# Flamingo block on one core: first transposes moved between the weight products, last group handled batch by batch

**Profiler page.** One profiled execution on the slowest core, in us unless ns is written; L12 is line 12 of the kernel. 1 busy time (PEld: TensorE's weight loads), 2 busy tenths in 40 slices (PEclk: granted clock), 3 DMA queues, 4 the chain that ended last, 5 costly groups with the idle time before them and its releaser, 6 DMA issues.

```text
span 81.3 us, 1571 instructions
## 1 busy us (share of the span) xinstructions
PE 69.5 (85%) x524; PEld 65.2 (80%) x524; DVE 55.1 (68%) x162; ACT 36.5 (45%) x98; POOL 54.9 (68%) x102
## 2 busy tenths in 40 slices
PE   2999899979999999999999999999999898905000
PEld 2998797967899999999999999999999797704000
DVE  2394823995369589939957962894697468972980
ACT  0052538736476519436751943585094436020000
POOL 6006557503898508889999998999998995149900
PEclk9999999999999999999999999999999999998555
DMA  1999999960000000030003003000300300300051
GB/s 16 274 371 353 349 347 348 348 186 0 0 4 0 0 0 8 0 133 0 0 23 110 8 0 129 0 0 0 129 8 0 129 0 0 129 0 0 0 194 65
DMA packets 7713, 7.44 MB, mean 92 GB/s; under 512 B 791, under 2 KB 7450, under 8 KB 7706
## 3 DMA queue, kind: packets, MB, share of 16 engines
q1 hardware_dynamic: 7376, 7.34, 28.0%
q10 hardware_dynamic: 330, 0.01, 0.2%
HBM read 5.25 MB, written 2.10 MB: 90 GB/s over the span
## 4 chain that ended last, share of the span: by engine, by line
PE 73%; DVE 14%; ACT 5%; issue 2%; POOL 2%; POOLq 0%; DVEq 0%; ACTq 0%
PE ps_K L514 16%; PE ps_Z L514 13%; PE ps_S L578 8%; PE ps_O L597 8%; PE ps_F L514 7%; PE ps_x1T L616 6%; PE ps_cT L509 4%; PE ps_xT L509 4%; PE ps_x1T L509 4%; ACT K_sb L205 2%; PE ps_S L586 2%; DVE cT_lo L372 2%; DVE out_sb L425 2%; DVE f_last L422 1%; DVE f_scaled L417 1%
## 5 line engine op out<-in xcount | busy, mean ns | idle before, releaser
L397 DVE SCALAR_TENSOR_TENSOR x_sb<-ps_O,recip_p,xb_sb 128x256 f32<-128x256 f32 x16 | 7.0, 479 | 10.4 <-PE ps_O L597 10.3
L314 POOL TENSOR_TENSOR f_biased<-f_scaled,bi_g 128x256 f32<-128x256 f32 x14 | 10.0, 735 | 3.8 <-DVE f_scaled L405 3.7
L308 POOL TENSOR_TENSOR xb_sb<-x_sb,bo_g 128x256 f32<-128x256 f32 x16 | 11.4, 733 | 0.5 <-ACT bo_g L241 0.5
L514 PE MATMUL ps_F<-wT,x1T_hi 128*128 128x256 f32 x32 | 8.6, 303 | 2.4 <-DVE f_scaled L405 2.3
L195 ACT CAST cT_hi<-ps_cT 128x512 fp32r<-128x512 f32 x8 | 4.7, 586 | 13.3 <-PE ps_cT L509 13.2
L296 POOL TENSOR_SCALAR xn<-x_sb,rstd_x,off_x 128x256 f32<-128x256 f32 x16 | 9.8, 621 | 0.5
L514 PE MATMUL ps_K<-cT_hi,wqk_hi 128*128 128x256 f32 x32 | 9.3, 290 | 0.9 <-DVE cT_lo L372 0.9
L514 PE MATMUL ps_Z<-woT_hi,cT_hi 128*128 128x256 f32 x32 | 9.7, 304 | 0.0
L514 PE MATMUL ps_K<-cT_hi,wqk_lo 128*128 128x256 f32 x32 | 9.0, 282 | 0.0
L514 PE MATMUL ps_K<-cT_lo,wqk_hi 128*128 128x256 f32 x32 | 9.0, 281 | 0.0
L514 PE MATMUL ps_Z<-woT_lo,cT_hi 128*128 128x256 f32 x32 | 9.0, 280 | 0.0
(11 more groups left out here) (102 smaller groups left out, 195.0 us busy)
## 6 DMA issues: line engine op xcount, KB each, us to landing
x_sb<-in_x_dram SPq DMA_DIRECT2D x8, 256.0 KB, 5.9
ctx_sb<-in_ctx_dram SPq DMA_DIRECT2D x8, 256.0 KB, 6.1
out_dram<-out_sb SPq DMA_DIRECT2D x7, 256.0 KB, 2.1
wq_sb<-in_L_xattn_Wq_dram SPq DMA_DIRECT2D x1, 256.0 KB, 3.1
wk_sb<-in_L_xattn_Wk_dram SPq DMA_DIRECT2D x1, 256.0 KB, 3.4
wo_sb<-in_L_xattn_Wo_dram SPq DMA_DIRECT2D x1, 256.0 KB, 4.5
w_sb<-in_L_ffn_weights_dram SPq DMA_DIRECT2D x1, 256.0 KB, 4.9
out_dram<-out_sb SPq DMA_DIRECT2D x2, 128.0 KB, 1.9
```

Source lines behind the costliest of these rows:

```text
L308: nc.gpsimd.tensor_tensor(xb_sb[:, r], x_sb[:, r], bo_g[:], ALU.add).then_inc(xb_done, 1)
L314: nc.gpsimd.tensor_tensor(f_biased[:, r], f_scaled[:, r], bi_g[:], ALU.add).then_inc(f_biased_done, 1)
L397: nc.vector.scalar_tensor_tensor(out=x1_sb[:, r], in0=ps_O[:, b], scalar=recip_p[:, r:r + 1], in1=xb_sb[:, r], op0=ALU.mult, op1=ALU.add). ...
L514: last = nc.tensor.matmul(dst, lhsT, rhs, start=(n == 0), stop=(n == len(pairs) - 1))
```

**Starting point.**

| what | value |
| --- | --- |
| median of three runs | 83.87 us |
| the profiled execution's own time | 83.47 us |
| its span | 81.3 us |
| TensorE busy (PE) | 69.5 us, 85% |
| VectorE busy (DVE) | 55.1 us, 68% |
| GpSimd busy (POOL) | 54.9 us, 68% |
| ScalarE busy (ACT) | 36.5 us, 45% |
| chain that ended last | PE 73%, DVE 14%, ACT 5% |

**Reference program.**

```python
# 16 batches, 128 queries, 128 keys, width 256, one head, float32
Q = layernorm(x) @ Wq.T + bq
K = ctx @ Wk.T + bk
p = softmax(where(mask, -inf, Q @ K.T))
x = x + tanh(g_xattn) * ((p @ ctx) @ Wo.T + bo)
w = (weights >= 0) * 2 - 1
y = clip(layernorm(x) @ w.T * scale + bias, -100, 100)
return x + tanh(g_ffn) * y
```

**Change tried.** At the start TensorE transposes the first ctx between the two folded products, and the first x ahead of `project_K(0)` instead of in its middle. ScalarE and VectorE evict and split this ctx in the matching order. In the loop, VectorE splits the next ctx (`split_cT(i + 1)`) ahead of the work on the FFN weights, which exists in iteration 0 alone. For group 7 the attention, the residual, the transposes, their two evictions and the FFN product go batch by batch, each batch with a PSUM bank of its own (banks that are free by then), so `last_group` and the FFN product wait for one batch, and no longer for group 6's `f_scaled`.

```diff
@@ -69,6 +69,9 @@
 
         ps_wqk = [k_bank[:, 0:D], z_bank[:, 0:D]]
         ps_woT = by_chunk(f_bank)
+
+        ps_O_last, ps_F_last = [o_bank[:, 0:D], k_bank[:, 0:D]], [z_bank[:, 0:D], s_bank[:, 0:D]]
+        ps_x1T_last = [t[:, 0:D].rearrange("p (c q) -> p c q", c=DC) for t in (xT_bank, cT_bank)]
 
         x_sb, ctx_sb = sb("x_sb", [P, B, D]), sb("ctx_sb", [P, B, D])
         xb_sb, x1_sb, out_sb = sb("xb_sb", [P, B, D]), sb("x1_sb", [P, B, D]), sb("out_sb", [P, B, D])
@@ -143,6 +146,8 @@
             sem(n) for n in ("cT_hi_done", "cT_lo_done", "xT_done", "K_done", "Z_done", "PT_done"))
         nmax_done, p_done, recip_done, xb_done, x1_done, x1T_hi_done, x1T_lo_done = (
             sem(n) for n in ("nmax_done", "p_done", "recip_done", "xb_done", "x1_done", "x1T_hi_done", "x1T_lo_done"))
+        O_last_prod, x1T_last_prod, F_last_prod, x1T_hi_last_done, x1T_lo_last_done = (
+            sem(n) for n in ("O_last_prod", "x1T_last_prod", "F_last_prod", "x1T_hi_last_done", "x1T_lo_last_done"))
         f_scaled_done, f_biased_done, f_clip_done, f_last_done, out_done, out_p_done, out_last_done = (
             sem(n) for n in ("f_scaled_done", "f_biased_done", "f_clip_done", "f_last_done", "out_done", "out_p_done",
                              "out_last_done"))
@@ -227,7 +232,8 @@
             for c in range(DC):
                 act.wait_ge(ps_wqk_ready, c + 1)
                 nc.scalar.copy(wqk_hi[:, c], ps_wqk[c]).then_inc(wqk_hi_ready, 1)
-            evict_cT_hi(0)
+                if c == 0:
+                    evict_cT_hi(0)
             act.wait_ge(ps_kbias_ready, 1)
             nc.scalar.copy(kbias[:], s_bank[:, 0:DC]).then_inc(kbias_ready, 1)
             act.wait_ge(ps_gate_ready, 1)
@@ -259,7 +265,9 @@
             evict_Z(G - 1)
             evict_PT(G - 1)
             evict_x1T_hi(G - 2)
-            evict_x1T_hi(G - 1)
+            for b in range(GB):
+                act.wait_ge(x1T_last_prod, b + 1)
+                nc.scalar.copy(x1T_hi[:, (G - 1) % 2, :, b * P:(b + 1) * P], ps_x1T_last[b]).then_inc(x1T_hi_last_done, 1)
 
         @block.gpsimd
         def _(pool):
@@ -409,12 +417,23 @@
                 dve.wait_ge(f_clip_done, g + 1)
                 nc.vector.tensor_tensor(out_sb[:, rows(g)], f_clip[:, g % 2], x1_sb[:, rows(g)], ALU.add).then_inc(out_done, 1)
 
+            def residual_last():
+                dve.wait_ge(p_done, GB * G)
+                nc.vector.reciprocal(recip_p[:, rows(G - 1)], psum_p[:, rows(G - 1)]).then_inc(recip_done, 1)
+                dve.wait_ge(recip_done, G)
+                dve.wait_ge(xb_done, GB * G)
+                for b in range(GB):
+                    r = (G - 1) * GB + b
+                    dve.wait_ge(O_last_prod, b + 1)
+                    nc.vector.scalar_tensor_tensor(out=x1_sb[:, r], in0=ps_O_last[b], scalar=recip_p[:, r:r + 1],
+                                                   in1=xb_sb[:, r], op0=ALU.mult, op1=ALU.add).then_inc(x1_done, 1)
+
             def last_group():
                 dve.wait_ge(rstd_1_done, G)
-                dve.wait_ge(F_prod, G)
                 for b in range(GB):
                     r = (G - 1) * GB + b
-                    nc.vector.scalar_tensor_tensor(out=f_scaled[:, r], in0=ps_F[:, b], scalar=rstd_1[:, r:r + 1],
+                    dve.wait_ge(F_last_prod, b + 1)
+                    nc.vector.scalar_tensor_tensor(out=f_scaled[:, r], in0=ps_F_last[b], scalar=rstd_1[:, r:r + 1],
                                                    in1=sc_g[:], op0=ALU.mult, op1=ALU.mult).then_inc(f_scaled_done, 1)
                     dve.wait_ge(f_scaled_done, r + 1)
                     nc.vector.tensor_tensor(f_biased[:, r], f_scaled[:, r], bi_g[:], ALU.add).then_inc(f_last_done, 1)
@@ -450,8 +469,8 @@
             for b in range(GB):
                 nc.vector.tensor_scalar(mask_blk[0:B, b, b:b + P], mask_u8[:], MASKED, place[0:B, b:b + 1], ALU.mult, ALU.mult
                                         ).then_inc(mask_ready, 1)
+            split_cT(0)
             split_wqk(1)
-            split_cT(0)
             stats_x(1)
             dve.wait_ge(woT_hi_ready, 1)
             nc.vector.scalar_tensor_tensor(out=woT_lo[:], in0=ps_woT, scalar=tanh_g[:, 0:1], in1=woT_hi[:].bitcast(F32),
@@ -468,13 +487,12 @@
                 max_of_scores(i)
                 if i >= 2:
                     scale_ffn_out(i - 2)
+                split_cT(i + 1)
                 if i == 0:
                     dve.wait_ge(w_loaded, 16)
                     nc.vector.tensor_scalar(w_sign2[:], w_sb[:], 0.0, 2.0, ALU.is_ge, ALU.mult).then_inc(sign2_done, 1)
                     dve.wait_ge(sign2_done, 1)
                     nc.vector.tensor_reduce(w_sum[:], w_sign2[:], AX.X, ALU.add).then_inc(w_sum_done, 1)
-                split_cT(i + 1)
-                if i == 0:
                     dve.wait_ge(w_sum_done, 1)
                     nc.vector.tensor_scalar(w_mean[:], w_sum[:], 1.0 / D, None, ALU.mult).then_inc(w_mean_done, 1)
                     dve.wait_ge(w_mean_done, 1)
@@ -494,9 +512,13 @@
             stats_x1(G - 2)
             final(G - 3)
             split_x1T(G - 2)
-            residual(G - 1)
+            residual_last()
             stats_x1(G - 1)
-            split_x1T(G - 1)
+            for b in range(GB):
+                dve.wait_ge(x1T_hi_last_done, b + 1)
+                at = (slice(None), (G - 1) % 2, slice(None), slice(b * P, (b + 1) * P))
+                nc.vector.tensor_tensor(x1T_lo[at], ps_x1T_last[b], x1T_hi[at].bitcast(F32), ALU.subtract
+                                        ).then_inc(x1T_lo_last_done, 1)
             scale_ffn_out(G - 2)
             last_group()
 
@@ -534,7 +556,7 @@
                     pe.wait_ge(wT_ready, 1)
                 transposes(ps_x1T, x1_sb[:, rows(g)]).then_inc(x1T_prod, 1)
 
-            def project_K(g, between=None):
+            def project_K(g):
                 pe.wait_ge(cT_lo_done, g + 1)
                 if g >= 1:
                     pe.wait_ge(K_done, DC * g)
@@ -546,8 +568,6 @@
                         w_hi, w_lo = (w[:, c, m * P:(m + 1) * P] for w in (wqk_hi, wqk_lo))
                         pairs += [(w_hi, cT_hi[:, g % 2, c]), (w_hi, cT_lo[:, g % 2, c]), (w_lo, cT_hi[:, g % 2, c])]
                     last = accumulate(ps_K[:, m], pairs)
-                    if between and m == 0:
-                        between()
                 last.then_inc(K_prod, 1)
 
             def project_Z(g):
@@ -619,14 +639,16 @@
             for m in range(DC):
                 accumulate(ps_wqk[m], [(wk_sb[:, e, m * P:(m + 1) * P], wq2[:, e]) for e in range(DC)]
                            ).then_inc(ps_wqk_ready, 1)
-            transpose_ctx(0)
+                if m == 0:
+                    transpose_ctx(0)
             pe.wait_ge(bk_loaded, 16)
             for m in range(DC):
                 last = accumulate(s_bank[:, m:m + 1], [(wq2[:, e, m * P:(m + 1) * P], bk_col[:, e:e + 1]) for e in range(DC)])
             last.then_inc(ps_kbias_ready, 1)
             pe.wait_ge(gate_loaded, 32)
             nc.tensor.matmul(o_bank[:, 0:2], ones_1[:], gate_row[:], start=True, stop=True).then_inc(ps_gate_ready, 1)
-            project_K(0, between=lambda: transpose_x(0))
+            transpose_x(0)
+            project_K(0)
             pe.wait_ge(wo_loaded, 16)
             transposes(ps_woT, wo_sb).then_inc(ps_woT_ready, 1)
             pe.wait_ge(rows_loaded, 48)
@@ -655,10 +677,25 @@
             project_Z(G - 1)
             transpose_p(G - 1)
             transpose_x1(G - 2)
-            attend(G - 1)
+            pe.wait_ge(PT_done, G)
+            pe.wait_ge(Z_done, G)
+            pe.wait_ge(x1_done, GB * (G - 1))
+            for b in range(GB):
+                nc.tensor.matmul(ps_O_last[b], PT_sb[:, (G - 1) % 2, b], Z_sb[:, (G - 1) % 2, b], start=True, stop=True
+                                 ).then_inc(O_last_prod, 1)
             ffn(G - 2)
-            transpose_x1(G - 1)
-            ffn(G - 1)
+            for b in range(GB):
+                r = (G - 1) * GB + b
+                pe.wait_ge(x1_done, r + 1)
+                for c in range(DC):
+                    last = nc.tensor.transpose(ps_x1T_last[b][:, c], x1_sb[:, r, c * P:(c + 1) * P], ident[:])
+                last.then_inc(x1T_last_prod, 1)
+            for b in range(GB):
+                pe.wait_ge(x1T_lo_last_done, b + 1)
+                pairs = []
+                for c in range(DC):
+                    pairs += [(t[:, (G - 1) % 2, c, b * P:(b + 1) * P], wT[:, c]) for t in (x1T_hi, x1T_lo)]
+                accumulate(ps_F_last[b], pairs).then_inc(F_last_prod, 1)
 
 
 # ---- launch: one core; inputs and outputs as the reference has them ----
```

**Predicted.** TensorE was taken to bound the start and loop, a VectorE chain the last 7 us. The sum was 83.87 - 0.4 - 0.6 - 1.35 (1.65 saved, 0.3 given back) = 81.5 us, range 80.9 to 82.5.

**After the run.** The kernel now needs 2.9% less time.

The changed kernel took 81.16 us (median of 4 runs, 80.97 to 81.61) against 83.71 us (83.46 to 83.89) for the kernel before: a ratio of 0.9705, 95% interval 0.9652 to 0.9758, or 2.55 us less by the medians. The profiled execution took 81.27 us for a span of 79.5 us; before it was 83.47 us for 81.3 us.

What follows compares the result with a forecast made beforehand.

Steps and rivals of the forecast that it cites:

- The four transposes of x moved out of the middle of the first key projection: At the start: moved ahead, they fill TensorE's wait for the split of ctx; everything behind comes about 0.4 us earlier.
- The wait of 0.58 us for the split of ctx, behind the reduction of the FFN weights: First loop pass: splitting ctx first removes TensorE's wait, and the centred weights are still ready in time; 0.6 us saved.
- The loop is limited by TensorE, so the gain should reach the tail: In the loop: the 1.0 us gained ahead of it was claimed to carry through to the tail.
- its way to the other side: Loop absorbs the start's 1.0 us waiting for normed x, GpSimd slows VectorE's tail: 84.1 us; chance of slower 0.02.
- The last FFN product ahead of group 6's scaling: In the tail: batch 0's product runs under group 6's two scalings, so the final chain begins near 73.2, 1.65 us saved.
- VectorE slowed beside GpSimd: In the tail: more of VectorE's chain runs beside GpSimd's finish of group 6, giving back 0.3 us.

**Why the prediction was right, and where its sum was not.**

**Main cause.** The change is faster mainly because VectorE's final chain, the eight operations that finish the last group of batches, starts sooner. Counted from the last eviction of the value projection, that chain starts after 5.47 us and not after 7.35, 1.88 us sooner, and it ends after 10.44 us and not after 11.65, because it runs 0.67 us longer. With the old start and only the last group changed, the kernel took 81.72 us against 83.56: 1.84 of the 2.55 us of the whole change, and 0.3 to 0.4 us of these 1.84 lie outside the recorded span. With only the start changed it took 83.26 us, 0.3 us less by the medians (0.1 to 0.7 by the interval); the traces give the start 0.64 us.

**The four transposes of x moved out of the middle of the first key projection: 0.4 us forecast, 0.35 found.** The projection ended at 11.62 instead of 11.97 us. The transposes, 0.44 us long, filled a wait of 0.31 us for the split of ctx. The forecast had the weights' second split end at nearly the same time as the split of ctx had ended, 9.77 us; it ended at 9.39, and TensorE did not wait for it.

**The wait of 0.58 us for the split of ctx, behind the reduction of the FFN weights: gone, as forecast.** With the split first, the second key projection began at 15.95 instead of 17.00 us, 1.05 us for both steps. The centred weights, now later in VectorE's list, were ready in time: TensorE showed no wait for them. No run took these two steps apart; both are read from the traces.

**"The loop is limited by TensorE, so the gain should reach the tail": this step failed.** TensorE was 1.06 us ahead at the transposes of x1 (x after the attention) in the second loop pass (21.68 against 22.74), and then it stood still for 0.36 us. The normed x of group 2 hangs on statistics that GpSimd did for two groups in one piece: 1.02 us for the power of 4 columns, after VectorE had finished both groups. That chain moved forward by only 0.15 us (GpSimd began to norm x at 21.32 instead of 21.47). Before, TensorE came 0.6 us after x was ready. With the statistics split in two pieces the x was ready at 21.04, the wait was gone, and in the trace the last eviction of the value projection came 0.43 us sooner, counted from the end of the first weights product (59.43 us after it, against 59.86). That kernel took 80.77 us, from 81.16; the runs of the two overlap, so the trace shows the gain and the times do not by themselves. The prediction had named this wait as its way to the other side but put nothing for it in its sum.

**The last FFN product ahead of group 6's scaling: 1.65 us sooner forecast, 1.88 found.** The mechanism held, and it is two halves. With whole steps and only a bank of its own for the product, the chain began 0.86 us sooner. With the steps halved and in banks of their own, but the product still waiting for group 6's scaling, it began 0.92 us sooner. The term was somewhat too small: the smaller evictions and splits brought group 6's scaling forward by 0.37 us, from 5.05 us after the last eviction of the value projection to 4.68. The forecast start near 73.2 us had room for about 0.24 of that, by an estimate from the old rows, where the two scalings ended at 73.44.
In its own bank the product could start at 71.37 us, 0.19 us before VectorE's first read of the results of group 6. The Trainium skill's page "PSUM — Partial Sum Buffer", section "PSUM bank collisions raise a hardware error", has two engines on one bank at once as an error and not a delay. No run here shows that: the old wait of 2.28 us was a semaphore in the kernel, and it also kept the results of group 6 from being overwritten before VectorE had read them.

**VectorE slowed beside GpSimd: 0.3 us given back forecast, 0.67 found.** This term was mis-sized. Before, two operations of VectorE's final chain met GpSimd's finish of group 6; now the chain starts 2.52 us earlier in the span while that finish ends only 1.0 us earlier (76.12 instead of 77.13), and three meet it: an addition of 0.96 us, a clip of 0.75 and an addition of 0.91, which take 0.43, 0.41 and 0.42 us with that GpSimd work left out. Then the final chain takes 3.61 us and the kernel 79.96 us. So the cost beside GpSimd is 1.36 us in the new tail and 0.69 in the old one (4.30 less 3.61).
The Trainium skill's page "SBUF — State Buffer", section "Who interferes with whom", says that a VectorE instruction with two SBUF inputs, or in a two-port mode, shares ports with GpSimd, and that one with a single SBUF input outside those modes does not. The runs agree for the additions, whose two inputs lie in SBUF and which took more than twice as long, and for the scaling, with one input in PSUM, which took 0.47 us in both. The clip has one tensor input and slowed as well; in which mode it ran no row shows.

**Missing term: 0.4 us outside the span.** The time less the span fell from 2.17 to 1.77 us. It went with VectorE's last split being two instructions: put into the kernel with only the start changed, that gave 1.86 us in the one run it had, where two halves of ScalarE's eviction gave 2.18 and the last attention in two banks 2.21, also in one run each. By what mechanism is open; no row of the trace lies there.

**The sum.** Forecast: 0.4 + 0.6 + 1.65 - 0.3 = 2.35 us. Found: 0.64 + 1.88 - 0.67 + 0.4 = 2.25 us by the traces. The measured 81.16 us lie so near the forecast 81.5 in part by luck, because two misses nearly cancel: 0.36 us lost at a wait in the loop, against 0.4 us that the prediction did not know of. With that wait removed the kernel took 80.77 us, just below the range of 80.9 to 82.5. The tail's two errors (0.23 more sooner, 0.37 more given back) nearly cancel as well. The medians differ by 2.55 us, and their interval, 0.9652 to 0.9758, spans 2.0 to 2.9 us.

**What to carry to other kernels.**

Where the last stage waits for a buffer that the stage before it still reads, look for a buffer that has fallen free: here a bank and halved steps brought the final chain forward by 1.9 us, each alone by about half, and 0.7 us went back to contention. When a front gets earlier, walk down each other engine's list with the same shift: whatever does not move is the next wait, and in this kernel it lay 6 us behind the second projection, in statistics batched for two groups. When work on VectorE is pulled forward beside GpSimd, price each addition with both inputs in SBUF, and each clip, at what it takes with GpSimd busy.

**What the runs showed of the hardware that was not expected.**

- A 128x256 float32 addition on VectorE with both inputs in SBUF took 0.43 us alone and 0.91 to 0.96 us beside GpSimd; a clip took 0.41 and 0.75. GpSimd lost less: its last two additions took 1.59 us together, and 1.63 before, where the pair of additions of the same size ahead of them took 1.41 and 1.42, the first of these beside VectorE's slowed addition.
- The time outside the recorded span is 2.12 to 2.25 us in the kernels with the old last group and 1.75 to 1.87 in those with the new one, all of 1571 or 1572 instructions; within a kernel it kept to 0.12 us. One split on VectorE made in two halves moved it by 0.3 us, in one run. A comparison by spans alone would have missed it.
- The four matmuls of the first weights product took 0.38 us each in one run (only the start changed) and mostly 0.63 in another (the wait for group 6's scaling put back), right behind 20 warm-up transposes, though the granted clock reads 1.00 (the level of 2.4 GHz) from 1.5 us of the span on in both. What follows began at 6.56 and at 7.55 us, and the last eviction of the value projection came at 66.56 and at 67.39, so most of that first microsecond is still there in the tail. It may be part of why the runs of one kernel spread over up to 1.1 us; with one trace for each kernel that is not shown.
- In the profiled execution with only the bank of the last product changed, TensorE waited 1.40 us for ctx ahead of the second weights product, and that execution took 83.68 us where the three others took 81.95 to 81.98. In the changed kernel's own profiled run it waited for nothing there. That moving the ctx transposes forward made the kernel open to a late load is not shown: the chain that ended last in this execution goes over the load of x (until 7.08 us) and its norm, and the ctx transposes began at 7.86 us, where the kernel before began them at 7.82.
